# Routing ranks that start at the expert's first row, a normalization in two pieces, and the running sum on GpSimd

## The diff under test

The running sum `msum` starts at 32 x expert number on each of the 128 partitions in place of zero, so that the sum over partitions gives the expert's first row (4096 x expert) plus the counts; the reduction that picks a token's rank writes `slot` itself, and the instruction that made expert x 4096 + rank is gone. The counts subtract the start again. The instruction that adds a tile's mask to `msum` goes from VectorE to GpSimd, with a semaphore of its own (`ms_d`) that TensorE waits on. The multiplication of the exponentials by 1 / sum takes pieces of 7 and 9 heads in place of 7, 7 and 2.

```diff
-PIECES = ((0, 7), (7, 14), (14, 16))
+PIECES = ((0, 7), (7, 16))
...
-        RA = (12, 7)
+        RA = (11, 6)
...
-        RB = (3, 5)
+        RB = (2, 4)
...
# tensor
-                        pe.wait_ge(ra_d, t.done(RA0[l], RA[l]))
+                        pe.wait_ge(ms_d, t.done(T0))
                         if s.at(-6).exists(NT):
                             pe.wait_ge(rb_d, t.at(-1).done(RB0[l], RB[l], less=RB[l] - 1))
+                        pe.wait_ge(c_set, 3 + l)
...
-                pe.wait_ge(ra_d, RA0[l] + RA[l] * NT)
+                pe.wait_ge(ms_d, T0 + NT)
...
# vector
-                                        ALU.mult).then_inc(nrm_d, 1)
+                                        ALU.mult).then_inc(nrm_d, 1 + k)
...
-                        v.tensor_reduce(rt[:, qb, TOPK:], ohr[:, qb], AX.X, ALU.add).then_inc(rb_d, 1)
+                        with nc.allow_low_precision(reason="a row number plus zeros"):
+                            v.tensor_reduce(slot[:, tb.slot(4), :], ohr[:, qb], AX.X, ALU.add).then_inc(rb_d, 1)
...
-                        after_b(2)
-                        v.scalar_tensor_tensor(out=slot[:, tb.slot(4), :], in0=meta_b[:, M_E:M_E + TOPK], scalar=float(CAP),
-                                               in1=rt[:, qb, TOPK:], op0=ALU.mult, op1=ALU.add).then_inc(rb_d, 1)
...
-                    if in_a:
-                        after_a(TOP[l] + 5)
-                        v.tensor_tensor(msum[:, (qa + 1) % 2, :], msum[:, qa, :], mask, ALU.add).then_inc(ra_d, 1)
...
-                    if r.exists(NT):
-                        normalize(2)
...
-                if l == 1:
-                    v.memset(msum[:, 0, :], 0.0).then_inc(c_set, 1)
+                dve.wait_ge(c_ones, 14)
+                wait(dve, ms_d, l * NT)
+                v.tensor_scalar(msum[:, 0, :], per_e[:, 2, :], 1.0 / P, None, ALU.mult).then_inc(c_set, 1)
...
-                v.tensor_copy(nrow[:], XB[:, 0:E]).then_inc(tab_d, 1)
+                v.tensor_tensor(nrow[:], XB[:, 0:E], per_e[:, 2, :], ALU.subtract).then_inc(tab_d, 1)
...
# gpsimd
+                    t = s.at(-4)
+                    if t.exists(NT):
+                        q = t.slot(2)
+                        pool.wait_ge(ra_d, t.done(RA0[l], RA[l], less=RA[l] - TOP[l] - 5))
+                        wait(pool, rk_d, t.done(T0, less=1))
+                        pool.wait_ge(c_set, 3 + l)
+                        g.tensor_tensor(msum[:, (q + 1) % 2, :], msum[:, q, :], sent[:, q, :], ALU.add).then_inc(ms_d, 1)
```

More of the change, by code:

```diff
@@ L162, in build @@
         scat = [sem(f"scattered{k}") for k in range(4)]
-        id_d = sem("row_ids")
+        id_d, ms_d = sem("row_ids"), sem("rows_sent")
         gx_d, cnt_d, tab_d, all_d = sem("gate_exp"), sem("counts"), sem("tables"), sem("tables_spread")
@@ L526, in turn_over @@
                     mm(SC[0][:], w, m, start=True, stop=True)
-            pe.wait_ge(c_set, 3)
+            pe.wait_ge(c_set, 2)
             turn_over(28, idle[:, 0:P], idle[:])
@@ L1173, in attention @@
                     if in_b and l == 1:
-                        after_b(4)
+                        after_b(3)
                         v.scalar_tensor_tensor(out=meta_b[:, M_W:M_W + TOPK], in0=ex2[:, qb, 2:4], scalar=ex2[:, qb, 5:6],
```

## The computation

```python
# x: (4, 1024, 256), ctx_768: (4, 77, 192); 16 heads of 64
x = x + tanh(g_xattn[0]) * xattn0(layernorm(x), ctx_768, ...)   # softmax over 77 keys
x = x + tanh(g_ffn[0])   * moe0(layernorm(x), ...)              # sigmoid gate + bias, top 2 of 8, relu squared
x = x + tanh(g_xattn[1]) * xattn1(layernorm(x), ctx_768, ...)
x = x + tanh(g_ffn[1])   * moe1(layernorm(x), ...)              # top 2 of 8, softmax of the two, gelu
```

## The kernel as it stood

| | before |
|---|---|
| time, median of 3 runs | 1319.03 us |
| profiled execution: time, span | 1317.13 us, 1315.4 us |
| TensorE (PE) busy | 1225.6 us (93%) |
| VectorE (DVE) busy | 1025.5 us (78%) |
| ScalarE (ACT) busy | 852.1 us (65%) |
| GpSimd (POOL) busy | 675.5 us (51%) |
| chain that ended last | PE 66%, DVE 22%, issue 5%, ACT 2%, DMA 2% |

### Profiler output for the unedited kernel

The page is one execution under the profiler, slowest core; times in us unless marked ns, Lnnn a source line. Parts: engine busy times, 40 slices in busy tenths (PEclk is TensorE's granted clock), DMA queues, the critical chain, the costliest instruction groups (busy, mean ns, idle before and its releaser), DMA issues.

```text
span 1315.4 us, 35148 instructions
## 1 busy us (share of the span) xinstructions
PE 1225.6 (93%) x8236; PEld 1120.7 (85%) x8237; DVE 1025.5 (78%) x3797; ACT 852.1 (65%) x3147; POOL 675.5 (51%) x1034
## 2 busy tenths in 40 slices
PE   8989999999857999999999899999997489999997
PEld 7979999999746899999988799999986379999996
DVE  4769999999997666666656699999999756666664
ACT  4558888888853666666654688888887244444442
POOL 2413766666763344444453247777777614444444
PEclk8999999999988999999998999999999699999998
DMA  6001222224544344444450012222264224444443
GB/s 193 28 12 46 83 78 66 83 82 146 166 148 124 67 79 77 73 74 76 76 103 9 21 58 79 82 71 78 83 205 145 97 53 80 81 75 77 77 74 52
DMA packets 98214, 110.95 MB, mean 84 GB/s; under 512 B 11825, under 2 KB 88881, under 8 KB 98097
## 3 DMA queue, kind: packets, MB, share of 16 engines
q1 hardware_dynamic: 71504, 73.68, 18.8%
q0 software_dynamic: 26592, 35.93, 15.9%
HBM read 62.05 MB, written 47.51 MB: 83 GB/s over the span
## 4 chain that ended last, share of the span: by engine, by line
PE 66%; DVE 22%; issue 5%; ACT 2%; DMA 2%; POOL 1%; POOLq 1%; DVEq 0%; SPq 0%; PEldq 0%; PEld 0%; ACTq 0%
PE SC L534 10%; PE SC L536 10%; PE SC L535 10%; PE PT L763 5%; DVE PTl L1049 4%; PE YB L534 3%; PE YB L535 3%; PE YB L536 3%; DVE EX L1107 3%; PE MB L536 3%; PE MB L535 3%; PE MB L534 2%; PE PT L655 2%; PE SC L637 2%; DVE nmx L1059 2%
## 5 line engine op out<-in xcount | busy, mean ns | idle before, releaser
L868 ACT ACTIVATE EX<-SC,nmx 128x77 f32<-128x77 f32 x1024 | 319.3, 346 | 57.4 <-DVE nmx L1059 56.1
L868 ACT ACTIVATION_READ_ACCUMULATOR EX<-SC,nmx 128x1 f32 x1024 | 232.5, 228 | 0.0
L534 PE MATMUL YB<-VW,PTh 128*128 128x264 f32 x640 | 191.7, 300 | 2.0 <-DVE PTl L1049 2.0
L1553 POOL DMA_INDIRECT x_between<-yt,spot x71 | 110.4, 1555 | 150.5 <-DMA x_between<-yt,spot 115.3
L1553 POOL DMA_INDIRECT out<-yt,spot x71 | 109.6, 1544 | 151.4 <-DMA out<-yt,spot 84.1
L535 PE MATMUL YB<-VW,PTh 128*128 128x264 f32 x640 | 185.0, 289 | 0.0
L536 PE MATMUL YB<-VW,PTl 128*128 128x264 f32 x640 | 184.6, 288 | 0.0
L1508 POOL DMA_INDIRECT expert_rows_in<-xn,slot x128 | 142.3, 1112 | 51.7 <-issue 49.3
L534 PE MATMUL SC<-A,xTh 128*128 128x462 f32 (+1 forms) x384 | 142.1, 370 | 2.9 <-DVE xTl L1181 2.1
L535 PE MATMUL SC<-A,xTh 128*128 128x462 f32 (+1 forms) x384 | 136.2, 355 | 0.0
L536 PE MATMUL SC<-A,xTl 128*128 128x462 f32 (+1 forms) x384 | 136.1, 354 | 0.0
(11 more groups left out here) (306 smaller groups left out, 3623.0 us busy)
## 6 DMA issues: line engine op xcount, KB each, us to landing
xgt<-expert_rows_in SPq DMA_DIRECT2D x142, 132.0 KB, 2.5
Wraw<-in_up SPq DMA_DIRECT2D x16, 512.0 KB, 4.2
Wraw<-in_dn SPq DMA_DIRECT2D x16, 512.0 KB, 5.2
xin<-in_x SPq DMA_DIRECT2D x32, 128.0 KB, 2.1
xr<-in_x SPq DMA_DIRECT2D x32, 128.0 KB
x_between<-x SPq DMA_DIRECT2D x32, 128.0 KB, 2.2
xin<-x_between SPq DMA_DIRECT2D x32, 128.0 KB, 2.1
xr<-x_between SPq DMA_DIRECT2D x32, 128.0 KB
```

The source lines that it names most:

```text
L534: mm(ps, hi_w, hi_m, start=first, stop=False)
L868: m = f(EX[:, q, h * NKEY:(h + 1) * NKEY], SC[g][:, k:k + NKEY], ACT.Exp, bias=nmx[:, q, h:h + 1], accum_out=esum[:, q, h:h + 1])
L1553: g.indirect_dma_start(out=x, out_offset=bass.IndirectOffsetOnAxis(ap=spot[:, t.slot(4), :], axis=0), in_=yt[:, t.slot(4), :], in_offset=N ...
```

## On the chip

The edit hardly moved the run time (-0.3%).

The changed kernel takes 1314.28 us (median of 20 runs, 1310.97 to 1318.75) against 1318.15 us of the kernel before in the same measurement (20 runs); the ratio is 0.997, 95% interval 0.9961 to 0.9979. Measured once more later, the same program stood at 1317.0 against 1317.7 us, ratio 0.9997 (0.9986 to 1.0008). The gain is thus somewhere between nothing and 4 us, and 3.9 us by the first measurement.

The account below looks back on a forecast made before the run. VectorE was taken to bound layer 0's attention step, TensorE layer 1's at 8.47 us. Net 0.07 + 0.10 + 0.03 = 0.20 us over 32 layer 0 steps, 6.4 us, less 0.2 us, gave 1312.8 us (1309 to 1317, eight times in ten).

Parts of the forecast that it names:

- the one gain in the forecast: Layer 0 attention: VectorE sets the step, so 0.20 us less in each of 32 steps saves 6.4 us.
- a small loss: Ends of the layers: 0.2 us taken off the gain for GpSimd's later start on other work.
- the forecast's 6.2: Whole kernel: the 6.4 us gain of layer 0 less 0.2 us for GpSimd's later start at the layer ends.
- The running sum: VectorE's attention step: moving this instruction to GpSimd saves about 0.10 us, from two instructions in 0.21 us.
- The third piece: Normalization on VectorE, attention step: dropping this piece of 154 elements saves 0.20 us.
- the growth of the second piece: Normalization on VectorE, attention step: 154 more elements at 1.09 ns each give 0.17 us back.
- The slot instruction: VectorE's attention step: removing this instruction, the slot arithmetic, saves 0.07 us.
- Layer 1's steady steps: Layer 1 attention: TensorE stays the limit at 8.47 us a step; the saving becomes VectorE idle time, about zero gain.
- its way to a slower time: GpSimd waiting for the mask costs 1 us in each layer's last five steps: 10 us, about 1323 us; slower 0.06.

## Afterwards

### Why the time fell by less than forecast, and elsewhere

The forecast was 1312.8 us (1309 to 1317), and 1314.3 was measured against 1318.15 before, so the direction and the range held; the same program once more gave 1317.0 against 1317.7, at the edge of the range and not clear of no change. The reason given did not hold: the one gain in the forecast was in layer 0, where the steps became longer, and what the traces show of a gain lies at the end of layer 1, where the forecast had a small loss. That the number came near is luck. A step, below, is the distance between two starts of VectorE's residual instruction in an attention phase, 32 steps in each of two layers.

- **The main cause: the saving on VectorE in layer 0 was lost to a hold-up by GpSimd.** The forecast let the layer 0 step fall from 8.71 to 8.51 us, worth 6.4 us over 32 steps. This is the step of the forecast's reasoning that failed: in the traces the step rose from 8.69 to 8.80 us. Undisturbed, the changed stream does run a step in 8.43 us, 0.15 less than the 8.58 of the kernel before. But the second piece of the normalization, a multiplication of two operands in SBUF, started while GpSimd was adding the residual's bias, also from SBUF, and took 1.16 us in place of 0.79; before, it took 0.72 in place of 0.62. So 0.15 us were gained and 0.27 lost, a wait that the forecast had no term for. With the bias addition moved behind the piece and nothing else altered, the piece took 0.79 us, the step 8.47, and the kernel 1309.7 us against 1317.0 of the changed kernel on the same chip and 1317.7 of the kernel before (ratio 0.9944, 0.9927 to 0.996). That is 8.0 us in place of the forecast's 6.2.
- **Why the overlap grew.** GpSimd's step starts when VectorE has aggregated a tile's statistics late in its step. The third piece used to follow that aggregation; without it 0.66 us of VectorE's step are left behind it in place of 0.89, so that GpSimd comes 0.2 us later in VectorE's next step, and the absence of the slot instruction (expert x 4096 + rank) brings the piece 0.07 us earlier. The bias addition had 0.50 us to go when the piece began, in place of 0.21. With the normalization back in three pieces, and the rest of the change, it was 0.22, the piece took 0.73 us, and the step 8.64. The Trainium skill, SBUF — State Buffer, "Summary: rules for kernel authors", states that where a VectorE instruction with two SBUF inputs and a GpSimd instruction that reads SBUF run at once, the second to issue blocks until the first finishes. The traces agree on the order: the piece was held up where the addition came first, and where the piece came first, GpSimd's one-column instruction took 0.96 us in place of 0.27. The hold-up was 0.11 to 0.13 us shorter than what was left of the addition's record when the piece began.
- **The terms of the sum.** The running sum was priced at 0.10 us a step and was worth 0.01: it stood between the statistics of a tile and their aggregation, which are 0.44 us apart without it and 0.45 with it. With the sum back on VectorE the step was 8.81 us, unchanged. The third piece was priced at 0.20 and gave 0.23, with 0.03 of it in the instruction that then follows the aggregation; the growth of the second piece, 0.17, was right for a piece that nothing holds up, but in the steps it grew by 0.44, from 0.72 to 1.16, so 0.27 were missing. The slot instruction was priced at 0.07; with it back alone, 21 steady steps took 185.4 us against 184.9 and 185.0, so it was worth 0.02 to 0.03 a step, since a later piece is held up for less: 0.34 us in most steps and 0.27 in the others, in place of 0.37.
- **Layer 1's steady steps: right.** The forecast said that TensorE sets its step, at 8.47 us, and that nothing would come of the saving: 25 steps took 211.53 us before and after, and in the six other traces to within 0.01, whatever VectorE had to do. That equality shows it better than TensorE's busy time: in layer 0 with three pieces again TensorE was busy for all of 100 us too, and the step was 8.64.
- **The ends of the layers: wrong in sign, though the cost is there.** The forecast took 0.2 us off the gain for a later GpSimd, and its way to a slower time was 1 us in each of the last five steps. TensorE does wait for GpSimd's sum (16.1 us in six waits, the longest 5.5; before, 5.3 us in three for VectorE's), and behind the last residual of layer 1 this costs: from there to the first addition of results it takes 35.00 and 33.44 us in two traces, 31.55 before, and 31.22 with the sum alone back on VectorE. But the six steps ahead of it became shorter by more, from 66.37 us to 60.57 and 61.08. So the end of layer 1, from the 26th residual to the first addition of results, fell from 97.92 us to 95.57 and 94.52; the same stretch of layer 0 went from 109.79 to 108.23 and 110.30, so no clear change. This end, not the steady steps, is where the traces show a gain. A GpSimd that waits for the mask in the kernel before leaves it at 97.99, so that wait alone is not the cause. In the kernel before, VectorE instructions were held up there by GpSimd's weight subtractions: the slot instruction at 1007.64 us took 1.51 us behind one that began at 1007.10. In that stretch nine VectorE instructions took over 0.3 us more than such an instruction usually does, 9.4 us in all, and in the changed kernel five, 5.1 and 5.5 us in the two traces. That this makes the difference is not shown: with the sum alone back on VectorE it was seven and 8.3 us, and the end was shorter still. With the slot instruction alone put back into the changed kernel the end took 95.77 us, with the sum alone back on VectorE 93.89, and with three pieces alone 96.21. Each is nearer to the changed kernel than to the one before, and with the sum back even below it; which of the parts gives the gain, or whether any two do, stays open.
- **How large the gain is.** The stages of the two traces of the changed kernel sum to 2.0 and 0.8 us less than before (1.9 and 2.1 lost in 21 steps of layer 0; 1.6 gained and 0.5 lost at its end; 2.4 and 3.4 gained at layer 1's). The times say 3.9 us and 0.7 us in two measurements. Where the rest of the 3.9 comes from isn't settled; stages that the change doesn't touch vary by more than that between executions (below).

### What to carry to other kernels

Where VectorE goes from one instruction to the next and GpSimd works beside it, price a change of either stream also by what it moves over what: take the start of each GpSimd instruction that reads SBUF relative to VectorE's two-operand instructions, before and after, and give the GpSimd instruction a place in the step where VectorE's instructions read PSUM or have one operand in SBUF. Where the bias addition was moved behind the mask, it ran beside a maximum read from PSUM and the statistics of a tile, which took 0.46 and 0.41 us as they did without it. That an instruction is short doesn't protect it: the slot instruction, of two columns, was the one that took 1.51 us. An instruction that stands between two dependent ones may be free, as the running sum was between statistics and aggregation, so its price is the distance between those two with and without it, not its own distance to the next start. And an engine that starts its step from a point in another's should be read from that point: removing work behind the point makes it later in the next step, as GpSimd came 0.2 us later here.

### What the runs showed of the hardware that wasn't expected

A step that is shorter by 0.15 us of VectorE work became longer by 0.11 us and kept this length, 8.80 us, in nearly all steady steps and both traces: the two engines' streams lock to each other. GpSimd waits for VectorE's aggregation in each step and starts 0.27 us behind it, before and after, and is thereby at the same place in every one.

The executions differ in stages that no edit is meant to touch. In the eight traces the first residual of layer 0 begins at 103.42 to 109.25 us, and from the last addition of results in layer 0 to the first residual of layer 1 it takes 69.84 to 73.93 us. A single trace's span is therefore no measure of a change of this size; the sums over the same steps are.
